# Second convolution stage with the filter as the stationary operand, work by pairs of images, x loaded twice

**Trace summary.** The page is one execution under the profiler, slowest core; times in us unless marked ns, Lnnn a source line. Parts: engine busy times, 40 slices in busy tenths (PEclk is TensorE's granted clock), DMA queues, the critical chain, the costliest instruction groups (busy, mean ns, idle before and its releaser), DMA issues.

```text
span 622.4 us, 15404 instructions
## 1 busy us (share of the span) xinstructions
PE 613.0 (98%) x5208; PEld 601.8 (97%) x5209; DVE 418.1 (67%) x745; ACT 287.7 (46%) x777; POOL 0.2 (0%) x4
## 2 busy tenths in 40 slices
PE   8899999999999999999999999999999999999997
PEld 3699999999999999999999999999999999999997
DVE  5367767767767767767667667677676676676774
ACT  2345444444444444454454444544544544544541
POOL 0000000000000000000000000000000000000000
PEclk9999999999999999999999999999999999999999
DMA  8488998888998988888889889899898988888844
GB/s 271 91 228 258 247 257 257 261 244 256 259 243 261 256 252 253 261 250 256 252 247 264 243 262 261 237 269 257 231 272 260 235 255 272 248 256 255 259 121 136
DMA packets 157258, 151.79 MB, mean 244 GB/s; under 512 B 9408, under 2 KB 157120, under 8 KB 157248
## 3 DMA queue, kind: packets, MB, share of 16 engines
q1 hardware_dynamic: 157248, 151.66, 85.2%
HBM read 84.31 MB, written 67.31 MB: 244 GB/s over the span
## 4 chain that ended last, share of the span: by engine, by line
PE 96%; DMA 2%; DVE 1%; ACT 0%; issue 0%; DVEq 0%
PE psy L229 18%; PE psz L229 18%; PE psz L226 10%; PE psy L226 10%; PE psz L228 10%; PE psy L228 10%; PE psy L227 10%; PE psz L227 10%; DMA t_stage<-filters_reversed 1%; DMA filters_reversed<-grow 1%; DMA nets<-networks 0%; PE psz L219 0%; PE psy L206 0%; DVE angle L341 0%; DVE nearly L358 0%; DVE partly L353 0%
## 5 line engine op out<-in xcount | busy, mean ns | idle before, releaser
L298 ACT COPY z_raw<-psz 128x256 f32<-128x256 f32 x256 | 95.4, 372 | 308.7 <-PE psz L229 308.7
L385 DVE TENSOR_TENSOR z_lo<-psz,z_hi 128x256 fp32r<-128x256 f32 x256 | 108.2, 423 | 170.4 <-ACT z_hi L299 170.4
L229 PE MATMUL psy<-t_raw,z_raw 128*128 128x128 f32 x1024 | 196.4, 273 | 0.0
L229 PE MATMUL psz<-t_raw,x_raw 128*128 128x128 f32 x1024 | 196.4, 273 | 0.0
L393 DVE SCALAR_TENSOR_TENSOR y_out<-x_raw,bias_bc,psy 128x512 f32<-128x512 f32 x256 | 190.5, 744 | 4.6 <-PE psy L229 0.8
L226 PE MATMUL psz<-t_hi,x_hi 128*128 128x256 f32 x512 | 186.4, 364 | 2.8 <-DVE t_lo L401 2.8
L226 PE MATMUL psy<-t_hi,z_hi 128*128 128x256 f32 x512 | 186.4, 364 | 0.0
L229 PEld LDWEIGHTS psy<-t_raw,z_raw 128*128 128x128 f32 x1024 | 158.6, 190 | 0.0
L229 PEld LDWEIGHTS psz<-t_raw,x_raw 128*128 128x128 f32 x1024 | 158.6, 190 | 0.0
L228 PE MATMUL psz<-t_hi,x_lo 128*128 128x256 f32 x512 | 145.0, 283 | 0.0
L228 PE MATMUL psy<-t_hi,z_lo 128*128 128x256 f32 x512 | 145.0, 283 | 0.0
(11 more groups left out here) (30 smaller groups left out, 150.8 us busy)
## 6 DMA issues: line engine op xcount, KB each, us to landing
x_raw<-x_dram SPq DMA_DIRECT2D x256, 256.0 KB, 3.6
out_dram<-y_out SPq DMA_DIRECT2D x256, 256.0 KB, 2.9
t_stage<-filters_reversed SPq DMA_DIRECT2D x64, 256.0 KB, 4.9
nets<-networks SPq DMA_DIRECT2D x1, 258.0 KB, 2.9
filters_reversed<-grow SPq DMA_DIRECT2D x1, 192.0 KB, 3.3
decay_sb<-decay SPq DMA_DIRECT2D x1, 128.0 KB, 2.7
bias_bc<-bias_dram SPq DMA_DIRECT2D x1, 32.0 KB, 3.9
```

The lines of the kernel that those rows point to most:

```text
L229: return pe.matmul(ps[:, 0:H], raw, t_raw[:, parity, f, :], start=False, stop=True)
L298: nc.scalar.copy(z_raw[:, s, :], backwards(psz[:, s, 1, :]))
L385: nc.vector.tensor_tensor(z_lo[:, s, :], backwards(psz[:, s, 0, :]), z_hi[:, s, :].bitcast(F32), ALU.subtract).then_inc(z_lo_done, 1)
```

**Timings so far.**

| | before |
|---|---|
| median of 3 runs | 624.13 us (623.63 to 626.84) |
| the profiled execution's span | 622.4 us |
| PE busy | 613.0 us (98%) |
| DVE busy | 418.1 us (67%) |
| ACT busy | 287.7 us (46%) |
| granted TensorE clock | 9 tenths or more in every slice |
| DMA | 151.79 MB, 244 GB/s over the span |

**Task.**

```python
def _implicit_filter(z, w1, b1, w2, b2, w3, b3, wo, freq, t, deltas):
    h = jnp.sin(freq * (z @ w1 + b1))
    h = jnp.sin(freq * (h @ w2 + b2))
    h = jnp.sin(freq * (h @ w3 + b3))
    h = h @ wo
    decay = jnp.exp(-t * jnp.abs(deltas))
    return h * decay
...
k = jnp.einsum('ijk,imk->ijmk', hx, hy)[0]
k = jnp.transpose(k, (2, 0, 1))
fft_size = 2 * L
k_f = jnp.fft.rfft2(k, s=(fft_size, fft_size)) / fft_size
u_f = jnp.fft.rfft2(x.astype(jnp.float32), s=(fft_size, fft_size))
y = jnp.fft.irfft2(u_f * k_f, s=(fft_size, fft_size))[..., :L, :L]
out = y + x * bias[:, None, None]
```

**Change tried.** Stage 1 keeps its products, but is written for a pair of images at a time, and stage 2 turns the roles round: the Toeplitz blocks of the filter are the stationary operand, and the z of two images streams past them, 512 columns at a time, in nine float32r matmuls for two images (before: sixteen matmul calls for two images, of which four are full float32). All of z is therefore split into hi and lo (`z_hi`, `z_lo` of 128x512 for an image, before 128x256 with a `z_raw` beside them). The result comes out transposed, so that x is loaded a second time in a transposed order (`x_side`) for the bias term. PSUM now has two slots of two images in place of four of one; `x_hi` and `x_lo` too have two slots of two images. Stage 1 runs one pair ahead of stage 2, and x is split for pair q + 2 in step q. The host lays x out so that a pair is loaded and stored in rows of 4 KB. The Toeplitz matrices have four slots in place of two, and at the start only four pairs of x are loaded ahead of the filters.

All four entries of KINDS are "T", so that only the branches for "T" are executed.

```diff
-RING = 4
-BODY = 16
-LEAD = 2
...
+KINDS = "TTTT"
+TURN = len(KINDS)
+PAIRS = 2 * TURN
...
-        x_raw = sb("x_raw", [P, BODY, 2, S])
-        x_hi = sb("x_hi", [P, RING, S], F32R)
-        x_lo = sb("x_lo", [P, RING, S], F32R)
-        z_hi = sb("z_hi", [P, RING, S], F32R)
-        z_lo = sb("z_lo", [P, RING, S], F32R)
-        z_raw = sb("z_raw", [P, RING, S])
-        y_out = sb("y_out", [P, BODY, 2, S])
-        t_stage = sb("t_stage", [P, 2, 2, S])
-        t_hi = sb("t_hi", [P, 2, 2, S], F32R)
-        t_lo = sb("t_lo", [P, 2, 2, S], F32R)
-        t_raw = sb("t_raw", [P, 2, 2, H])
-        psz = ctx.enter_context(nc.psum_tensor("psz", [P, RING, 2, S], F32))
-        psy = ctx.enter_context(nc.psum_tensor("psy", [P, RING, 2, S], F32))
+        x_raw = sb("x_raw", [P, PAIRS, 2, 2, S])
+        x_side = sb("x_side", [P, 2 * len(TURNED), 2, 2, S])
+        y_out = sb("y_out", [P, PAIRS, 2, 2, S])
+        x_hi = sb("x_hi", [P, 2, 2, S], F32R)
+        x_lo = sb("x_lo", [P, 2, 2, S], F32R)
+        z_hi = sb("z_hi", [P, 2, 2, 2, S], F32R)
+        z_lo = sb("z_lo", [P, 2, 2, 2, S], F32R)
+        z_raw = sb("z_raw", [P, 2, 2, S])
+        t_stage = sb("t_stage", [P, TURN, 2, S])
+        t_hi = sb("t_hi", [P, TURN, 2, S], F32R)
+        t_lo = sb("t_lo", [P, TURN, 2, S], F32R)
+        t_raw = sb("t_raw", [P, TURN, 2, H])
+        psz = ctx.enter_context(nc.psum_tensor("psz", [P, 2, 2, 2, S], F32))
+        psy = ctx.enter_context(nc.psum_tensor("psy", [P, 2, 2, 2, S], F32))
...
-            def load_x(channel, slot):
-                for s in (slot, slot + 1):
-                    src = x[s % B, bass.ds(channel, 1), :, :].rearrange("o (k p) j -> p (o k) j", p=P)
-                    sp.dma_start(x_raw[:, s, :, :], src).then_inc(x_landed[slot // 2], 16)
-            def store_y(channel, slot):
-                for s in (slot, slot + 1):
-                    dst = out[s % B, bass.ds(channel, 1), :, :].rearrange("o (k p) j -> p (o k) j", p=P)
-                    sp.dma_start(dst, y_out[:, s, :, :]).then_inc(y_stored[slot // 2], 16)
-            def load_t(channel, parity):
-                src = bass.AP(grev.tensor, channel * GROW, [[1, P], [C * GROW, 2], [1, S]])
-                sp.dma_start(t_stage[:, parity, :, :], src).then_inc(t_landed[parity], 16)
+            def load_x(i, q):
+                channel = TURN * i + q // 2
+                src = x[bass.ds(channel, 1), q % 2, :, :].rearrange("o p e -> p (o e)")
+                sp.dma_start(x_raw[:, q, :, :, :].rearrange("p a k j -> p (a k j)"), src).then_inc(x_landed[q], 16)
+            def load_side(i, q):
+                slot = side_slot(q)
+                src = xt[bass.ds(len(TURNED) * i + slot // 2, 1), q % 2, :, :].rearrange("o p e -> p (o e)")
+                dst = x_side[:, slot, :, :, :].rearrange("p h a r -> p (h a r)")
+                sp.dma_start(dst, src).then_inc(side_landed[slot], 16)
+            def store_y(i, q):
+                channel = TURN * i + q // 2
+                dst = out[bass.ds(channel, 1), q % 2, :, :].rearrange("o p e -> p (o e)")
+                sp.dma_start(dst, y_out[:, q, :, :, :].rearrange("p a k j -> p (a k j)")).then_inc(y_stored[q], 16)
+            def load_t(i, c):
+                src = bass.AP(grev.tensor, (TURN * i + c) * GROW, [[1, P], [C * GROW, 2], [1, S]])
+                sp.dma_start(t_stage[:, c, :, :], src).then_inc(t_landed[c], 16)
...
-            for slot in range(0, BODY, 2):
-                load_x(slot // B, slot)
+            for q in range(PAIRS // 2):
+                load_x(0, q)
             sp.wait_ge(rows_ready, 3)
             sp.dma_start(grev, grow[:, :]).then_inc(rows_stored, 16)
             sp.wait_ge(rows_stored, 16)
-            load_t(0, 0)
-            load_t(1, 1)
-            sp.wait_ge(t_split, 1)
-            sp.wait_ge(t_raw_done, 1)
-            load_t(2, 0)
+            first = bass.AP(grev.tensor, 0, [[1, P], [1, S]])
+            sp.dma_start(t_stage[:, 0, 0, :], first).then_inc(t_first_landed, 16)
+            second = bass.AP(grev.tensor, C * GROW, [[1, P], [1, S]])
+            sp.dma_start(t_stage[:, 0, 1, :], second).then_inc(t_landed[0], 16)
+            for c in range(1, TURN):
+                load_t(0, c)
+            for q in range(PAIRS // 2, PAIRS):
+                load_x(0, q)
+            for q in range(PAIRS):
+                if q // 2 in TURNED:
+                    load_side(0, q)
 
             def iteration(i, last):
-                for m in range(1, BODY, 2):
-                    sp.wait_ge(y_done, BODY * i + m + 1)
-                    store_y(CHANNELS * i + m // B, m - 1)
+                for q in range(PAIRS):
+                    if q % 2 == 0 and not last:
+                        sp.wait_ge(t_split, TURN * i + q // 2 + 1)
+                        sp.wait_ge(t_raw_done, TURN * i + q // 2 + 1)
+                        load_t(i + 1, q // 2)
+                    sp.wait_ge(y_done, 2 * PAIRS * i + 2 * q + 2)
+                    store_y(i, q)
                     if not last:
-                        load_x(CHANNELS * (i + 1) + m // B, m - 1)
-                    q = m // B
-                    if m % B == 1 and not (last and q + 3 >= CHANNELS):
-                        sp.wait_ge(t_split, CHANNELS * i + q + 2)
-                        sp.wait_ge(t_raw_done, CHANNELS * i + q + 2)
-                        load_t(CHANNELS * i + q + 3, (q + 3) % 2)
+                        load_x(i + 1, q)
+                        if q // 2 in TURNED:
+                            load_side(i + 1, q)
...
-            def product(ps, hi, lo, raw, parity, f):
-                pe.matmul(ps, hi, t_hi[:, parity, f, :], start=True, stop=False)
-                pe.matmul(ps, hi, t_lo[:, parity, f, :], start=False, stop=False)
-                pe.matmul(ps, lo, t_hi[:, parity, f, :], start=False, stop=False)
-                return pe.matmul(ps[:, 0:H], raw, t_raw[:, parity, f, :], start=False, stop=True)
-            def stage1(i, m, first=False):
-                s, parity = m % BODY, m // B % 2
-                if m % 2 == 0:
-                    pe.wait_ge(x_split, PAIRS * i + m // 2 + 1)
-                if m % B == 0 and not first:
-                    pe.wait_ge(t_split, CHANNELS * i + m // B + 1)
-                    pe.wait_ge(t_raw_done, CHANNELS * i + m // B + 1)
-                elif m == 0:
+            def product(ps, hi, lo, raw, c, f):
+                pe.matmul(ps, hi, t_hi[:, c, f, :], start=True, stop=False)
+                pe.matmul(ps, hi, t_lo[:, c, f, :], start=False, stop=False)
+                pe.matmul(ps, lo, t_hi[:, c, f, :], start=False, stop=False)
+                return pe.matmul(ps[:, 0:H], raw, t_raw[:, c, f, :], start=False, stop=True)
+            def stage1(i, pair, first=False):
+                q = pair % PAIRS
+                s, c = q % 2, q // 2
+                pe.wait_ge(x_split, PAIRS * i + pair + 1)
+                if first:
                     pe.wait_ge(first_split, 1)
-                for jc in range(2):
-                    j = slice(jc * P, jc * P + P)
-                    mm = product(psz[:, s % RING, jc, :], x_hi[:, s % RING, j], x_lo[:, s % RING, j],
-                                 x_raw[:, s, 1, j], parity, 0)
-                mm.then_inc(z_product, 1)
-            def stage2(i, m):
-                s, parity = m % RING, m // B % 2
-                pe.wait_ge(z_lo_done, BODY * i + m + 1)
-                for ic in range(2):
-                    r = slice(ic * P, ic * P + P)
-                    mm = product(psy[:, s, ic, :], z_hi[:, s, r], z_lo[:, s, r], z_raw[:, s, r], parity, 1)
-                mm.then_inc(y_product, 1)
-            for m in range(LEAD):
-                stage1(0, m, first=True)
+                elif q % 2 == 0:
+                    pe.wait_ge(t_split, TURN * i + pair // 2 + 1)
+                    pe.wait_ge(t_raw_done, TURN * i + pair // 2 + 1)
+                for a in range(2):
+                    for jc in range(2):
+                        j = slice(jc * P, jc * P + P)
+                        mm = product(psz[:, s, a, jc, :], x_hi[:, s, a, j], x_lo[:, s, a, j],
+                                     x_raw[:, q, a, 1, j], c, 0)
+                    mm.then_inc(z_product, 1)
+            def stage2_data(i, q):
+                s, c = q % 2, q // 2
+                for a in range(2):
+                    pe.wait_ge(z_lo_done, 2 * PAIRS * i + 2 * q + a + 1)
+                    for ic in range(2):
+                        r = slice(ic * P, ic * P + P)
+                        mm = product(psy[:, s, a, ic, :], z_hi[:, s, 0, a, r], z_lo[:, s, 0, a, r],
+                                     z_raw[:, s, a, r], c, 1)
+                    mm.then_inc(y_product, 1)
+            def stage2_filter(i, q):
+                s, c = q % 2, q // 2
+                far, near = slice(0, H), slice(H, S)
+                pe.wait_ge(z_lo_done, 2 * PAIRS * i + 2 * q + 2)
```

(202 more changed lines are left out.)

**After the run.** Run time went up by 0.6%.

The changed kernel takes 627.63 us (median of 20 runs, 627.01 to 629.4) where the kernel before takes 623.72 us on the same chips. The ratio is 1.006, with a 95% interval of 1.0045 to 1.0076: slower by 0.6%, where 639 us had been forecast. The profiled execution has a span of 625.5 us, before 622.4.

The account below looks back on a forecast made before the run. The prediction took the chain of splits on ScalarE and VectorE, ending in x_lo, to set the pace: 2.32 + 2.44 = 4.76 us a pair, 0.12 more than before, 15 us over 128 pairs; 624 + 15 = 639 us, range 612 to 668.

Parts of the forecast that it names:

- rows of 4 KB: DMA of x and stores: must be at least 1.2 times as fast as 286 GB/s for 639 us; assumed, no row prices them.
- the start: Before the steady part: may gain about 1 us, as the first filter's load is cut in two.
- TensorE's own work: Stages 1 and 2 of a pair: 2.32 + 2.00 = 4.32 us, 0.32 less, 41 us in all if TensorE alone bound.
- The chain of waits: From stage 1's end over z_hi, z_lo, x_lo to the next stage 1: 2.44 us, TensorE waiting some 0.44 every pair.
- The handover from VectorE to TensorE: Last term before the next stage 1, from DVE to TensorE: 0.14 us.
- the last store: End of the kernel: twice as large, may give back the about 1 us gained at the start.

**Why the direction was right and the size wrong.**

**The main cause.** The change cuts TensorE's own work from 4.64 to 4.39 us for a pair of planes, 32 us in all, and all of that is lost to one wait: x of the pair after next is split behind z of the next pair, on both ScalarE and VectorE, so that TensorE has only stage 2 to do until x_lo is ready. x_lo came 2.19 us after stage 2 began and stage 1 could start at 2.25 or 2.43 us, where stage 2 takes 2.16. Stage 1 itself took 2.30 to 2.33 us behind the pause and 2.24 without one. So the mean period became 4.655 us, 0.015 more than before. With the two splits exchanged on both engines and nothing else, the kernel took 592.91 us, the period was 4.39 us in every pair, and the ratio to the kernel before 0.9497 (0.9455 to 0.9538).

**The chain of waits was named rightly, and its size was the step that failed.** The prediction summed the chain from the end of stage 1 over z_hi, z_lo and x_lo back to stage 1 as 0.29 + 0.63 + 0.69 + 0.69 + 0.14 = 2.44 us at every pair. Measured it was 0.28 + 0.63 + 0.60 + 0.68 + 0.06 = 2.25 at one pair and 2.43 at the next, 2.34 in the mean. The term that was mis-sized is z_lo: it was put at its full length, 0.69, and x_lo started 0.60 us after it, as two operations of VectorE back to back do here. That is 0.09 of the 0.10 us. The handover from VectorE to TensorE, taken as 0.14 from a row of the start, came out right in the mean, but by luck: it is 0.06 where TensorE has one wait, and 0.24 where two more waits, on the filter's semaphores, stand behind it. With those put ahead of it the kernel took 619.75 us and the periods of the steady part were 4.59. So the period was 4.655 and not 4.76 us, which is 13 us less over some 124 pairs.

The sum also had the start at nothing (1 us gained, and given back by the last store); it came 3 us earlier, and 5.4 us were lost to a wait that was not forecast (below). Together that makes 10.6 of the 11.4 us by which 639 was too high; the rest was not traced. The lost 5.4 us hid a part of the miss. With the load of the first transposed x moved forward, so that they were not lost, the kernel took 622.17 us, 17 below the forecast, and its ratio to the kernel before is 0.9966 (0.9948 to 0.9984). That the changed kernel came out slower, as forecast, was therefore luck: the period cost 1.9 us (4.655 against 4.64), the start gave 3, and only the loss that was not foreseen turned the sum. What was right, and by its reasons, is that the gain on TensorE would be lost to this chain.

**TensorE's own work was priced well.** Nine matmuls of 512 columns were put at 2.00 us, 0.222 each, from the warm-up. With the splits exchanged they started 0.23 us apart, which makes 2.07, and stage 1's 2.32 was right: the two together are 4.39 us, where 4.32 had been forecast. Taken by themselves stage 2 is 2.16 and stage 1 2.24, because 0.09 us change sides. The first two starts of stage 2 are 0.32 us apart in place of 0.23. The first two of stage 1 are 0.12 apart, where they follow a float32r matmul of stage 2, in place of the 0.20 that stands there behind a full float32 one, as in every product of the kernel before:

```profile
303.97 0.28 PE L224 MATMUL psz<-t_lo,x_hi 128*128 128x256 f32 x1
...
304.35 0.37 PE L223 MATMUL psz<-t_hi,x_hi 128*128 128x256 f32 x1
304.55 0.28 PE L224 MATMUL psz<-t_lo,x_hi 128*128 128x256 f32 x1
```

Here, in the kernel with the splits exchanged, stage 1 starts at 303.85, so that the first distance is 303.97 - 303.85 = 0.12 and the one of the second product 304.55 - 304.35 = 0.20.

**The start was half foreseen.** It came 3 us earlier, where the prediction had 1; and the last store gave nothing back, since from TensorE's last matmul to the end it was 3.9 us, before 4.2. The prediction did not see that the first transposed x stood behind the four loads of x for pairs 4 to 7: VectorE waited 5.7 us for it and TensorE 4.1, TensorE's granted clock then fell to 0.50 for about 3 us, from 2.4 to 1.2 GHz, and 5.4 us were lost. With that load ahead of the others the kernel took 622.17 us, and the clock stayed at 1.00. So the spans add up: -3.0 for the start, +5.4 for this wait, +0.6 for all the rest is the 3.1 us between 622.4 and 625.5.

**DMA was no bound.** The prediction assumed, without a row that shows it, that rows of 4 KB would be at least 1.2 times as fast as rows of 1 KB. That held: they moved 361 to 369 GB/s in the changed kernel's steady part, and 388 with the splits exchanged, where 286 had been worked out for the kernel before. Without the second load of x (the bias term then takes x in the wrong order), 31% fewer bytes, the steady periods were the same and the kernel took 621.98 us, which is the start's loss given back.

**The work by pairs is not free either.** With stage 2 turned back to data as the stationary operand, and the work still by pairs, the kernel took 625.21 us, ratio 1.002 (0.9993 to 1.0047), though its start is 3 us earlier. By its trace, stage 1 starts 0.09 us after stage 2 is through at every second pair: x_lo, held up by x_hi on ScalarE, is ready only 0.15 us before stage 2 is through, and the handover with the waits on the filter takes 0.24. This kernel with another order of the splits or of the waits was not run.

**What to carry to other kernels.**

When a change shortens the stage that TensorE has in hand while the other engines prepare its next input, add up the chain of that input in program order on every engine it crosses; if the chain is as long as the new stage, the gain is lost until the order is changed. Put the work that depends on nothing recent (here the split of x, whose data had landed long before) ahead of the work that has just been released, and, in a loop, put the waits that are long satisfied ahead of the one that comes last; that gave 8 us here. When you add up such a chain, take the distance between two starts for operations that follow each other on one engine, and their length only where another engine waits for the result. In a period that repeats, read starts and not busy shares: TensorE was shown as 97% busy in the changed kernel and 98% with the splits exchanged, and the second is 35 us faster.

**What the runs showed of the hardware.**

- A DMA queue's busy share near 1 did not mean that it was full. It was 0.98 to 1.01 at 361 to 369 GB/s, 1.02 at 388 GB/s with the splits exchanged, and 1.03 to 1.05 at 396 to 414 GB/s after the start. The Trainium skill says so too (Perfetto Trace Analysis, section Identifying the Most-Contended Engine: with 16 DMA engines occupancy misleads). This trace agrees with it, by those numbers.
- The 388 GB/s between DRAM and SBUF, reads and writes together, were held for 100 us by one core alone, in the kernel with the splits exchanged. The Trainium skill (DMA: Bandwidth & Descriptors, section Where 436 GB/s comes from) has about 358 GB/s as what binds such transfers, and beside its table of measurements that this is the share with both cores of a pair streaming. The measurement here, with no other core of the program at work, is above it.
- Two further semaphore waits of TensorE, against values that change with the loop, cost 0.18 us together when they stand behind the wait that comes last, even if long satisfied: 0.24 against 0.06 us from x_lo's end to the first matmul of stage 1. In the last iteration, where they are constants, the changed kernel's periods were 4.57 to 4.59 us in all pairs. Whether it is the wait or the arithmetic of its value that costs was not tried.
- Two 128x512 operations of VectorE back to back started 0.60 us apart although each is shown 0.68 or 0.69 us long (z_lo at 301.96, x_lo at 302.56).
- One idle stretch of TensorE of 4.1 us was followed, some 1 us after its work resumed, by about 3 us at half the granted clock, and in the kernel with the waits on the filter put ahead, where it was idle for 4.15 us, the clock was half as well. The repeated pauses of the steady part, 0.1 to 0.3 us in 4.7, left the clock at 1.00, and so did the single idle stretch of 3.5 us at the start of the kernel with the splits exchanged.
